# Neighbour merging and a five-part segment sum in the first edge phase of a four-layer graph network, with set-up moved to steps 64 to 67 and the zeroing transfers issued by GpSimd

### Which function is being tuned?

```python
h = jnp.maximum(_layernorm(x), 0.0)
# layer 0: sum the edge attributes at src, then a two-layer net with batch norm
agg = jax.ops.segment_sum(edge_attr_32, src, num_segments=3125)
t = relu(concat([h, agg], 1) @ W1.T + b1)
x = x + (((t - mean(t)) * rsqrt(var(t) + eps)) * gamma + beta) @ W2.T + b2
h = jnp.maximum(_layernorm(x), 0.0)
# layer 1: a message of 32 values per edge from h[src], the edge's direction and a
# small net of the edge weight, added at dst
x = x + zeros.at[dst].add(message(h[src], edge_weight, edge_attr_3))
h = jnp.maximum(_layernorm(x), 0.0)
# layer 2: three rounds of out = clip(0.9 * A_w @ out + 0.1 * h, 0, 1), A_w normalised weights
# layer 3: three rounds of z = batchnorm(relu(A_c @ z)), A_c normalised edge counts
```

### What does the change do?

1. **Segment sum of phase 0.** The low place takes 640 values instead of 256 and the high digit 5 instead of 13: 5 matmuls of 320 columns per chunk take the place of 4 of 416. The two precision parts lie side by side in one matmul and are added when the sums are read. VectorE builds `prod0` for the four chunks of a step in one operation, and it builds 2 or 3 of the 4 one-hots of each step itself, ScalarE the rest.
2. **Merging in phase 0.** A step merges its own pair of chunks and also looks at the chunk before and the chunk behind it (6 blocks of 128 x 128 per step instead of 16 per group of two steps, ScalarE's part in four short squares and one rectify). `live` tells which edges of a chunk stay.
3. **Adds.** Each add waits for the add two places ahead of it instead of a group waiting for all of the group before; in phase 1 the adds are spread evenly over the steps, with 16 left behind the last step.
4. **Set-up** moves from steps 0 to 3 to steps 64 to 67; the loads of x and of the directions move behind the loads of step 51.
5. **Zeroing.** 40 transfers of 2 MB are issued by GpSimd in a row before the adds, instead of 40 by ScalarE between its steps.

```diff
-PARTS = (2, 5)
-HI = [-(-NA // n) for n in PARTS]
+PARTS = 5
+HI = NA // PARTS
+SUM0 = (0, 1, 4, 5, 6)
-FIRST = 80
+FIRST = 320
+TAIL = 16
+LOADS_AT, SETUP_AT = 13, 16
...
+            size = BIG // ZERO_PIECES
+            for t in range(ZERO_PIECES):
+                pool.dma_start(both[t * size:(t + 1) * size, :].rearrange("(p i c) o -> p i (c o)", p=P, i=2),
+                               zeros[:, 0:size // P].unsqueeze(1).broadcast_to([P, 2, size // P])).then_inc(s_zeroed, 16)
...
-            def add(first_c, n):
-
-                pool.wait_ge(s_idx, (first_c + n) // 2)
-                if first_c:
-                    pool.wait_ge(s_add, 16 * first_c)
-                for c in range(first_c, first_c + n):
-                    pool.indirect_dma_start(both, bass.IndirectOffsetOnAxis(ap=sc_idx[:, c:c + 1], axis=0),
-                                            sc_val[:, c // 2, c % 2, :], None, bounds_check=last_entry,
-                                            compute_op=ALU.add).then_inc(s_add, 16)
+            def add(c):
+
+                pool.wait_ge(s_idx, c // 2 + 1)
+                if c >= CH // 2 and c % 2 == 0:
+                    pool.wait_ge(s_add[1], 16 * (c // 2))
+                if c >= 2:
+                    pool.wait_ge(s_add[c % 2], 16 * (c // 2))
+                pool.indirect_dma_start(both, bass.IndirectOffsetOnAxis(ap=sc_idx[:, c:c + 1], axis=0),
+                                        sc_val[:, c // 2, c % 2, :], None, bounds_check=last_entry,
+                                        compute_op=ALU.add).then_inc(s_add[c % 2], 16)
...
-            added = 4 * FIRST
+            added = FIRST
             for s in range(STEPS):
-                if s + 1 < STEPS:
-                    gather(s + 1, (0, 1))
-                n = 4 if added < CH // 2 else 2
-                if added + n <= 2 * (STEPS + s + 1 - BEHIND):
-                    add(added, n)
-                    added += n
-                if s + 1 < STEPS:
-                    gather(s + 1, (2, 3))
-                if CH // 2 <= added <= 2 * (STEPS + s - BEHIND):
-                    add(added, 2)
-                    added += 2
-            for c in range(added, CH, 2):
-                add(c, 2)
+                for half in range(2):
+                    if s + 1 < STEPS:
+                        gather(s + 1, (2 * half, 2 * half + 1))
+                    upto = FIRST + (CH - TAIL - FIRST) * (2 * s + half + 1) // (4 * STEPS) * 2
+                    for c in range(added, min(upto, 2 * (STEPS + s + 1 - BEHIND))):
+                        add(c)
+                        added += 1
+            for c in range(added, CH):
+                add(c)
...
+            def compare_near(s, q):
+
+                act.wait_ge(s_krow[q], s * 8 - q * 8 + 16)
+                if not first(s, 1):
+                    act.wait_ge(s_same, s)
+                for lo, n, col, of in ((0, 1, 0, near[:, 0, ds(s, 1)]), (1, 2, 0, key[:, ds(2 * s, 1)]),
+                                       (3, 2, 0, key[:, ds(2 * s + 1, 1)]), (5, 1, 1, near[:, 1, ds(s, 1)])):
+                    act.activation(key_gap[:, lo * P:(lo + n) * P], keyrow[:, q, col * P:(col + n) * P], ACT.Square,
+                                   scale=-1.0, bias=of).then_inc(s_gap, 1)
+                act.wait_ge(s_gap, 4 * s + 4)
+                if not first(s):
+                    act.wait_ge(s_ded, s - 1)
+                act.activation(same[:, q, :, :].rearrange("p b e -> p (b e)"), key_gap[:, :], ACT.Relu, scale=-1.0,
+                               bias=1.0).then_inc(s_same, 1)
...
+            def scatter0(s, q, k):
+                if k in by_act(q):
+                    pe.wait_ge(s_oh[0], s + 1)
+                else:
+                    pe.wait_ge(s_ohv, s + 1)
+                pe.wait_ge(s_prod[0], 4 * s + 4)
+                for part in range(PARTS):
+                    mm = pe.matmul(ps[:, SUM0[part], 0:HI * 2 * FEAT], onehot0[:, q, k, part * P:(part + 1) * P],
+                                   prod0[:, q, k, :, :].rearrange("p a m -> p (a m)"), start=False, stop=False,
+                                   skip_group_check=True)
+                mm.then_inc(s_sum[0], 1)
...
+            def phase0(s, k4):
+                q = k4 % 2
+                scatter0(s, q, 0)
+                scatter0(s, q, 1)
+                if not is_last(s):
+                    merge_near(s + 1, 1 - q)
+                scatter0(s, q, 2)
+                scatter0(s, q, 3)
+                if not is_last(s):
+                    merge_second(s + 1, 1 - q)
...
             def phase0(s, k4, u):
-                q, g, slot = k4 % 2, u * 2 + k4 // 2, k4 // 2
-                if q:
-                    mark_group(g, slot)
+                q, slot = k4 % 2, k4 // 2
+                mark_earlier(s, q)
+                V.tensor_tensor(high0[:, q, :, :], iota_a[:, :].unsqueeze(1).broadcast_to([P, 4, HI]),
+                                a_src[:, ds(4 * s, 4)].unsqueeze(2).broadcast_to([P, 4, HI]), ALU.is_equal)
                 dve.wait_ge(s_attr[q], 32 * u + 16 * slot + 16)
                 V.tensor_scalar(rows0[:, q, :, 0, :].bitcast(I32), attr[:, q, :, :].bitcast(I32), -4096, None,
                                 ALU.bitwise_and).then_inc(s_hi, 1)
+                if not first(s):
+                    dve.wait_ge(s_sum[0], 4 * (s - 1))
+                for k in range(len(by_act(k4)), 4):
+                    ins = V.tensor_scalar(onehot0[:, q, k, :], iota_b[:, :], b_src[:, ds(4 * s + k, 1)], None,
+                                          ALU.is_equal)
+                ins.then_inc(s_ohv, 1)
                 dve.wait_ge(s_hi, s + 1)
                 V.tensor_tensor(rows0[:, q, :, 1, :], attr[:, q, :, :], rows0[:, q, :, 0, :],
                                 ALU.subtract).then_inc(s_rows, 1)
+                dve.wait_ge(s_dead, s + 1)
+                live_entries(s, q, 0)
                 dve.wait_ge(s_rows, s + 1)
-                for k in range(4):
-                    split_products(s, q, k)
-                    if q and k == 2:
-                        group_entries(g, slot)
-                if q:
-                    group_places(g)
+                V.tensor_tensor(prod0[:, q, :, :, :], high0[:, q, :, :].unsqueeze(3).broadcast_to([P, 4, HI, 2 * FEAT]),
+                                rows0[:, q, :, :, :].rearrange("p k t f -> p k (t f)").unsqueeze(2)
+                                .broadcast_to([P, 4, HI, 2 * FEAT]), ALU.mult).then_inc(s_prod[0], 4)
+                dve.wait_ge(s_ded, s + 1)
+                live_entries(s, q, 1)
+                entries(s, q)
+                entry_places(s)
```

More of the change, by code:

```diff
@@ L156, in gnn_program @@
         sc_val = edge(PAIRS, 2, 2)
[L157 to L161, removed]
+        near = edge(2, STEPS)
+        keyrow = edge(2, 2 * P)
+        key_gap = edge(6 * P)
+        same = edge(2, 6, P, dt=BF16)
+        same_tri = edge(2, 2, P, dt=BF16)
+        live = edge(2, 2, dt=BF16)
+        high0 = edge(2, 4, HI)
+        offs = sb("offs", [P, 2])
         attr = sb("attr", [P, 2, 4, FEAT])
@@ L270, in gnn_program @@
         s_idx = sem("scatter_rows_ready")
-        s_add = sem("entries_added")
+        s_add = [sem(f"entries_added{q}") for q in range(2)]
         s_dist = [sem(f"p{n}_dist_ready") for n in range(2)]
         s_oh = [sem(f"p{n}_onehot_ready") for n in range(2)]
+        s_ohv = sem("p0_onehot_dve_ready")
         s_hi = sem("high_parts_ready")
@@ L348, in is_last, with part_sums, by_act @@
             return isinstance(s, int) and s >= STEPS - n
[L350 to L354, removed]
+        def part_sums(part, width):
+            c0 = part % 3 * HI * width
+            return ps[:, part // 3, c0:c0 + HI * width]
+        def by_act(k4):
+            return (0, 1) if k4 % 2 else (0,)
         def half_used(r, k, half):
@@ L409, in load0 @@
                              ea32_in[:, ds(s * (4 * FEAT), 4 * FEAT)]).then_inc(s_attr[q], 16)
-            for s in range(2):
+            for s in range(4):
                 load0(s, s, 0)
+            with sp.Fori(1, LOADS_AT) as u:
+                for k4 in range(4):
+                    load0(u * 4 + k4, k4, u)
             sp.dma_start(x[:, :, :], x_in.rearrange("(a b) f -> b a f", b=P)).then_inc(s_in["x"], 16)
             sp.dma_start(rel[:, :, :], ea3_in).then_inc(s_in["rel"], 16)
-            for s in range(2, 4):
-                load0(s, s, 0)
             for dst, src in loads:
                 sp.dma_start(dst, src).then_inc(s_in["wts"], 16)
-            with sp.Fori(1, STEPS // 4) as u:
+            with sp.Fori(LOADS_AT, STEPS // 4) as u:
                 for k4 in range(4):
@@ L425, in load1 @@
             def load1(s, q, t):
+                sp.wait_ge(s_gap, 4 * STEPS + 2 * (s - 1) if not first(s) else 4 * (STEPS - 1 + s))
                 load_keys(s + STEPS, q)
@@ L432, in _ @@
             steps(sp, load1)
-            sp.wait_ge(s_add, 32 * PAIRS)
+            for q in range(2):
```

(139 more changed lines are left out.)

160 lines of the change are left out of this document (61 added, 99 removed).

### Where does the old version spend its time?

One profiled execution on the slowest core, in us unless ns is written; L12 is line 12 of the kernel. 1 busy time (PEld: TensorE's weight loads), 2 busy tenths in 40 slices (PEclk: granted clock), 3 DMA queues, 4 the chain that ended last, 5 costly groups with the idle time before them and its releaser, 6 DMA issues. The chain is left out here.

```text
span 3749.1 us, 70920 instructions
## 1 busy us (share of the span) xinstructions
PE 3109.1 (83%) x19209; PEld 2344.3 (63%) x19210; DVE 3005.9 (80%) x6500; ACT 2537.9 (68%) x3633; POOL 2142.0 (57%) x1592
## 2 busy tenths in 40 slices
PE   2778888888877888899999999999999986556656
PEld 2665555555555676788877788877888861113246
DVE  6889999999976766799999999999999994442054
ACT  3899999999956556587888888788888752221000
POOL 0026666666637888888878888888888870000000
PEclk7899999999987888899999999999999997788878
DMA  8973233332313222233333333333333329998840
GB/s 334 375 294 39 38 41 39 39 38 40 40 19 57 36 34 36 36 52 49 49 50 50 50 51 50 49 50 50 50 51 50 49 39 425 426 419 354 363 192 5
DMA packets 279439, 422.73 MB, mean 113 GB/s; under 512 B 151559, under 2 KB 201864, under 8 KB 272856
## 3 DMA queue, kind: packets, MB, share of 16 engines
q1 hardware_dynamic: 113320, 224.50, 17.6%
q0 software_dynamic: 138624, 42.72, 14.8%
q10 hardware_dynamic: 27440, 154.84, 10.0%
HBM read 290.44 MB, written 131.45 MB: 113 GB/s over the span
## 5 line engine op out<-in xcount | busy, mean ns | idle before, releaser
L533 POOL DMA_INDIRECT both<-kept x784 | 1304.6, 1664 | 660.6 <-DVE kept L1159 248.6
L860 PE MATMUL ps<-prod,big 128*128 128x170 f32 x7840 | 1237.2, 319 | 129.5 <-DVE prod L1189 129.4
L860 PEld LDWEIGHTS ps<-prod,big 128*128 128x128 f32 x7840 | 1187.5, 197 | 250.0 <-DVE prod L1189 245.4
L542 POOL DMA_INDIRECT kept<-feat_dram,kept x784 | 824.5, 1052 | 292.2 <-issue 181.0
L865 PE MATMUL ps<-prod,onehot 128*128 128x416 f32 x3136 | 802.8, 389 | 217.9 <-DVE prod L1199 135.4
L641 ACT ACTIVATE big<-iota_b,kept 128x256 f32<-128x256 f32 (+1 forms) x1568 | 914.7, 654 | 0.0
L1199 DVE SCALAR_TENSOR_TENSOR prod<-iota_a,kept,prod 128x832 fp32r<-128x832 f32 x784 | 805.9, 1079 | 48.7 <-DVE prod L1215 46.8
L865 PEld LDWEIGHTS ps<-prod,onehot 128*128 128x128 f32 x3136 | 550.5, 194 | 443.8 <-DVE prod L1199 373.0
L646 ACT ACTIVATE big<-big 128x2560 f32<-128x2560 f32 x196 | 458.0, 2337 | 392.8 <-PE ps L860 392.8
L914 PE MATMUL ps<-w2mix,kept 65*128 65x384 f32 x1568 | 566.2, 503 | 27.7 <-ACT kept L690 22.0
L1351 DVE TENSOR_REDUCE kept<-kept 128x80 f32<-128x1280 f32 x392 | 561.6, 1472 | 0.0
(11 more groups left out here) (208 smaller groups left out, 2463.6 us busy)
## 6 DMA issues: line engine op xcount, KB each, us to landing
both<-big ACTq DMA_DIRECT2D x40, 2000.0 KB, 9.4
big<-both SPq DMA_DIRECT2D x50, 1600.0 KB, 11.0
adj_w<-kept ACTq DMA_DIRECT2D x32, 800.0 KB, 33.6
big<-adj_w SPq DMA_DIRECT2D x32, 800.0 KB, 12.1
big<-adj_w ACTq DMA_DIRECT2D x32, 800.0 KB, 12.0
kept<-keys_dram SPq DMA_DIRECT2D x98, 256.0 KB, 3.4
kept<-keys_dram SPq DMA_DIRECT2D x196, 128.0 KB, 3.1
kept<-in_wT SPq DMA_DIRECT2D x196, 128.0 KB
```

What stands on the lines that cost most here:

```text
L533: pool.indirect_dma_start(both, bass.IndirectOffsetOnAxis(ap=sc_idx[:, c:c + 1], axis=0), sc_val[:, c // 2, c % 2, :], None, bounds_check= ...
L542: pool.indirect_dma_start(gath[:, s % 2, k, :], None, feat_dram, bass.IndirectOffsetOnAxis(ap=src_i[:, 4 * s + k:4 * s + k + 1], axis=0), ...
L860: mm = pe.matmul(part_sums(n, part, width), onehot[:, q, k, mine], prod[:, q, k, 0:HI[n] * width], start=False, stop=False, skip_group_che ...
```

### How long did it take before?

| | us |
|---|---|
| median of 3 runs | 3755.12 (3753.99 to 3763.98) |
| profiled execution | 3751.21, span 3749.1 |
| TensorE busy | 3109.1 (83%) |
| VectorE busy | 3005.9 (80%) |
| ScalarE busy | 2537.9 (68%) |
| GpSimd busy | 2142.0 (57%) |
| HBM traffic | 290.44 MB read, 131.45 MB written |

### Faster or slower?

New time over old: 0.9768, so faster.

The kernel takes 3670.64 us (median of four runs, 3667.27 to 3672.81). The kernel before took 3755.99 us beside it, 85 us more. The ratio to the kernel before is 0.9768, with a 95% interval of 0.9751 to 0.9785. The profiled execution has a span of 3667.0 us, 82.1 us less than the 3749.1 us of before.

What follows compares the result with a forecast made beforehand. ScalarE was to set phase 0's step, and TensorE the pace of phase 1 behind its first steps. 3755 - 95 (phase 0) - 70 (phase 1) = 3590 us, between 3525 and 3670 us.

Steps and rivals of the forecast that it cites:

- 95 us from a faster phase 0: Phase 0: ScalarE sets a step of 4.6 us, 0.5 us less per step, about 95 us over 196 steps.
- 70 us from phase 1: Early phase 1: 2.3 adds per step instead of 4 let GpSimd keep up with gathers, saving about 70 us.
- 18 or so: Phase 1: the first steps in which fewer adds would let GpSimd keep up, worth about 70 us.
- TensorE's work sets the pace behind the first steps: Phase 1 after the first 18 or so steps: TensorE's work sets the pace and is unchanged.
- a step of 4.6 us: Phase 0: ScalarE's work of 4.5 us with its gaps sets a 4.6 us step; VectorE needs 4.2 us.
- The way to the other side: Phase 0: merge chain becomes the cycle, step 5.7 us, 120 us more, phase 1 gain lost: 3830 us; slower given 0.07.
- Set-up and zeroing: Set-up only moves, some 30 us of VectorE either way; a new zeroing issuer gains little, early steps vary by 10 us.

### Why the direction was right and half of the gain was missing

The forecast was 3590 us, 165 us less than before. It was the sum of 95 us from a faster phase 0 and 70 us from phase 1. Measured were 3670.6 us, 85 us less: phase 1 started 110.9 us earlier and then took 29.0 us longer. Phase 0 thus gave 16 us more than forecast and phase 1 came out 99 us worse; the first error hid a part of the second, and that is luck, not insight.

- **The cause of the measured gain** is the shorter phase 0. Its last product starts at 970.6 instead of 1085.6 us, 115.0 us earlier, and the first gather of phase 1 starts 110.9 us earlier. The sum over five parts with one product operation per step brought the step from 5.1 to 4.40 us. Put into the kernel before by itself, it alone gave 4.49 us.
- **The step that failed is phase 1.** The prediction read that VectorE waits 85.3 us for gathers in the first 20 steps and took some 70 us of it as time that spreading the adds would remove. It was the same work in another place: GpSimd does a fixed number of gathers and adds in phase 1, and it was the limit in both parts of it. Behind the first steps it needed 9.2 us for four gathers and two adds, and the steps took 9.1 us. It waited for nothing there but its own gaps of 0.3 us, although the waits listed were those of TensorE and VectorE. VectorE was close behind, busy for 97% of that stretch. Spreading evened the steps out at about 10 us and did not lower the sum. With the old order of adds put back into the changed kernel it took 3657.6 us, against 3670.6 us. The prediction also took the steps with four adds for "18 or so"; by the code they are 32, and VectorE's wait for gathers adds up to 133.8 us over them (1134 to 1550 us of the kernel before).
- **That GpSimd sets phase 1** is shown by moving work off it: 24 more adds ahead of the first gather, in time in which GpSimd stood idle, made the kernel 3623.0 us, 47.6 us less. The prediction's sentence that TensorE's work sets the pace behind the first steps was wrong.
- **What was given back** is 29.0 us between first gather and last add (1951.7 before, 1980.7 us after). GpSimd's lines split it: its adds are busy 16.7 us longer, and 10.6 us more pass idle before them. The longer adds go with the even order: an add takes 1.63 to 1.64 us on average in phase 1 of the five kernels with that order and 1.59 to 1.60 us in the three with the old one. Why it does is open. Leaving 6 instead of 16 adds for the end took 7.7 us off the stretch (1973.0 us), as 9.7 us less pass idle before the adds. The old order with the short end took 1963.0 us, 11 us above the kernel before, with gathers that are 9.2 us longer in sum; that is not explained. These parts of a few us come from one trace per kernel.
- **Phase 0 was mis-sized low.** The forecast had ScalarE set a step of 4.6 us, 0.5 us less, and 95 us in all. That ScalarE sets the step was right: from 500 to 900 us it was busy for 390.5 us and waited for no other engine, VectorE was busy for 363.0 us. The step measured 4.40 us. The prediction added up ScalarE's instructions end to end; their durations do sum to 425.2 us there, 4.67 us a step, but they overlap, and ScalarE is busy for only 4.29 us of a step. Over 196 steps 0.7 us would be 137 us. While the table is zeroed a step takes 5.5 us (nine products in 50 us), as before, and ScalarE waits there 38.9 us for key loads between 60 and 250 us. Some 35 to 40 steps thus gain nothing, which leaves about 110 us (an estimate from these numbers). The Trainium skill, "DMA: Bandwidth & Descriptors", section "Queues, rings and completion order", says that each DMA engine serves its queues in turn, a whole packet at a time. The small key loads beside 2 MB transfers at 420 GB/s agree with that, but no run here isolates it.
- **The adds of phase 0 were left out of the prediction.** 320 of them stand ahead of the first gather. The new merging gives ScalarE only 0.09 us per step. But each chunk is merged with both neighbours, so by the code any two adds that follow one another can be in flight together, each waiting only for the one two places ahead. That merging is needed for this is read from the code; no run tried one without the other. An add in phase 0 took 2.66 us with the segment sum alone and 2.3 us in the changed kernel. Without the shorter wait the faster phase 0 is mostly lost: the segment sum alone gave 40 us (3722.8 us), since GpSimd ended its 320 adds only at 1099 us. With every pair of adds in phase 0 waiting for all before it, the changed kernel took 3900.5 us, 230 us more, at an unchanged pace of the products.
- **The way to the other side** that was named, a merge chain that becomes the cycle of phase 0, did not come: VectorE waits 13.2 us in 91 steps for ScalarE's comparison, and TensorE's 0.8 us per step are waits for products.
- **Set-up and zeroing** were called neutral. The first add starts at 233.1 instead of 254.5 us. With ScalarE issuing the zeroing again and the set-up left in its new place it started at 231.7 us, so the issuer is not the cause, and the moved set-up is the likely one; no run moved it alone. The 21 us go to GpSimd, which has 49.5 us to spare at the end of phase 0 in the changed kernel, so they should not show in the time of this one.

### What carries over to other kernels?

An engine at 80% busy can be the limit, here beside two others at 96 and 97%: add up its instructions from start to start, gaps of issue included, for one step and compare the sum with the step. Where an engine was the limit of a whole phase, moving its work between the steps of that phase gained nothing (3657.6 us with the adds in the old order, 3670.6 us with them spread); work taken out of the phase, into time in which the engine stood idle, did (3623.0 us). When a stage gets shorter, look for the other engine that has to be done by its end as well, here GpSimd with its 320 adds, before counting the gain.

### What was not expected of the hardware?

An indirect add of 128 rows mostly occupies GpSimd for 1.54 to 1.64 us (1.62 us in the median). When the next one has to wait for it, it starts 2.1 to 2.5 us after the end of the add it waits for, at the quiet end of phase 1. In phase 0, with every pair waiting for all before it, that wait was 2.5 us on average over 130 waits and 5.8 us at most. With one pair in flight an add cost 2.85 us at the quiet end of phase 1, but 3.19 us in phase 0, and 1.9 us where gathers fill the wait. The Trainium skill, "DMA: Bandwidth & Descriptors", section "Anatomy of one DMA — SWDGE (gpsimd) path", puts most of the fixed cost of about 2.0 us into the confirmation of the last write; the 2.1 to 2.5 us here agree with it, and the waits in phase 0 are longer.

TensorE's granted clock moved with the order of the adds alone. In the changed kernel with the old order it was 0.84 from 1200 to 1400 us, in steps of about 13 us, and 1.00 from 1600 to 2400 us, in steps of 9.3 us; with the even order it was 0.95 and 0.94. 1.00 is the level of 2.4 GHz; a mean between mixes it with 1.2 GHz. By the code, the matmuls per step are the same in all of them.
